# Decays written to DRAM in several copies, and read back with neighbouring partitions on different copies

## The edit

The own decays are stored four times, by one DMA whose source repeats; the prefix decays twice, by two DMAs. The loads then read partition p from copy p mod 4 (mod 2 for the prefix), with the repeat as the outermost dimension. The queue waits for three stores. The table of PSUM banks is also another one, with the same order of fills.

```diff
--- before.py
+++ after.py
@@ -33,6 +33,8 @@
 WARM = (10, 2)
 RING = 5
 
+OWN_COPIES, PRE_COPIES = 4, 2
+
 FT = -(-FFALL // P)
 MT = INTER // P
 MBLK = INTER // 512
@@ -64,18 +66,18 @@
     [(("xr", 0), 0), (("xr", 1), 1), ("xn", 2), ("dt", 3), (("x", 0), 4), (("x", 1), 5), (("x", "bc"), 6), ("gate", 7),
      ("cum", 0), (("x", 2), 1), (("x", 3), 2), (("g", 0), 3), (("up", 0), 4), (("x", 4), 7), (("xt", 0, PRE), 0),
      (("xt", 0, OWN), 5), (("z", 1), 1), (("z", 0), 6), (("x", 5), 0), (("z", 2), 5), ("eye", 2), ("sb", 7), (("x",
-     6), 6), (("z", 3), 3), (("xt", 1, PRE), 7), (("xt", 1, OWN), 5), (("x", 7), 4), (("g", 2), 0), (("up", 2), 1),
-     (("cy", 0), 7), (("g", 1), 3), (("up", 1), 5), (("cy", 1), 0), (("xt", 2, PRE), 6), (("xt", 2, OWN), 3), (("y",
-     0), 5), (("y", 1), 4), (("ht", 0), 7), (("cy", 2), 6), (("g", 3), 3), (("up", 3), 7), (("xt", 3, PRE), 0),
-     (("xt", 3, OWN), 5), (("g", 4), 3), (("up", 4), 1), (("y", 3), 6), (("y", 2), 0), (("ht", 3), 5), (("cy", 3), 3),
-     (("ht", 2), 4), (("ht", 1), 1), ("op", 7), ("ssq", 0), ("down", 3), (("x1t", 0), 6), (("x1t", 1), 1), (("mg", 0),
-     4), (("mu", 0), 0), (("mg", 1), 7), (("mht", 1), 6), (("mht", 0), 1), (("mu", 1), 5), (("mdown", 0), 3),
-     (("mdown", 1), 4), (("mht", 2), 6), (("mht", 3), 1)])
+     6), 6), (("z", 3), 3), (("xt", 1, PRE), 7), (("xt", 1, OWN), 5), (("x", 7), 4), (("g", 2), 1), (("up", 2), 3),
+     (("cy", 0), 0), (("g", 1), 7), (("up", 1), 1), (("cy", 1), 5), (("xt", 2, PRE), 6), (("xt", 2, OWN), 7), (("y",
+     0), 1), (("y", 1), 4), (("ht", 0), 0), (("cy", 2), 6), (("g", 3), 7), (("up", 3), 0), (("xt", 3, PRE), 5),
+     (("xt", 3, OWN), 1), (("g", 4), 7), (("up", 4), 3), (("y", 3), 6), (("y", 2), 5), (("ht", 3), 1), (("cy", 3), 7),
+     (("ht", 2), 4), (("ht", 1), 3), ("op", 0), ("ssq", 5), ("down", 7), (("x1t", 0), 6), (("x1t", 1), 3), (("mg", 0),
+     4), (("mu", 0), 5), (("mg", 1), 0), (("mht", 1), 6), (("mht", 0), 3), (("mu", 1), 1), (("mdown", 0), 7),
+     (("mdown", 1), 4), (("mht", 2), 6), (("mht", 3), 3)])
 FILLS = {key: (bank, sum(b == bank for _, b in FILL_ORDER[:n])) for n, (key, bank) in enumerate(FILL_ORDER)}
 assert len(FILLS) == len(FILL_ORDER)
 
 
-def build(nc, x, wx, wgu, wz, wd, wo, mi, mo, pack_a_in, pack_b_in, pack_c_in, decay_rows, out):
+def build(nc, x, wx, wgu, wz, wd, wo, mi, mo, pack_a_in, pack_b_in, pack_c_in, own_rows, pre_rows, out):
     with ExitStack() as ctx:
         def sb(name, shape, dt=F32):
             return ctx.enter_context(nc.sbuf_tensor(name, shape, dt))
@@ -274,17 +276,17 @@
 
             def load_decays(n):
 
-                sp.wait_ge(decays_out, 2 * 16)
+                sp.wait_ge(decays_out, (1 + PRE_COPIES) * 16)
                 heads = slice(n * HEADS // 2, (n + 1) * HEADS // 2)
                 sp.dma_start(m[:, n * GROUPS // 2:(n + 1) * GROUPS // 2, :, :].rearrange("p d h t -> p (d h t)"),
-                             decay_rows[0, heads, :].rearrange("h t -> (h t)").partition_broadcast(P)).then_inc(decays_in[n], 16)
+                             own_rows[:, heads, :].rearrange("c h t -> c (h t)").partition_broadcast(P // OWN_COPIES)).then_inc(decays_in[n], 16)
 
             def load_carried():
-                sp.wait_ge(decays_out, 2 * 16)
+                sp.wait_ge(decays_out, (1 + PRE_COPIES) * 16)
                 for a in range(2):
                     heads = slice(a * HEADS // 2, (a + 1) * HEADS // 2)
                     sp.dma_start(cp[HD * a:HD * a + HD, :, :].rearrange("p j t -> p (j t)"),
-                                 decay_rows[1, heads, :].rearrange("h t -> (h t)").partition_broadcast(HD)).then_inc(carried_in, 16)
+                                 pre_rows[:, heads, :].rearrange("c h t -> c (h t)").partition_broadcast(HD // PRE_COPIES)).then_inc(carried_in, 16)
 
             def load_wo(half):
                 tiles = slice(half * CT // 2, (half + 1) * CT // 2)
@@ -743,9 +745,10 @@
                 reached(act, "first_zeroed")
                 made(act.activation(decay_t.rearrange("h s t -> h (s t)")[:, 1:2 * P], pb[0:HEADS, P + 1:3 * P], ACT.Exp), "decay_t_ready")
                 reached(act, "decay_t_ready")
-                act.dma_start(decay_rows[0], decay_t[:, 0, :]).then_inc(decays_out, 16)
-
-                act.dma_start(decay_rows[1].rearrange("(a j) t -> j a t", a=2), decay_t[:, 1, :]).then_inc(decays_out, 16)
+                act.dma_start(own_rows.rearrange("c h t -> h c t"), decay_t[:, 0, :].unsqueeze(1).to_broadcast([HEADS, OWN_COPIES, P])).then_inc(decays_out, 16)
+
+                for c in range(PRE_COPIES):
+                    act.dma_start(pre_rows[c].rearrange("(a j) t -> j a t", a=2), decay_t[:, 1, :]).then_inc(decays_out, 16)
                 is_free(act.activation(carry[:], pb[:, 0:HEADS], ACT.Exp), "cum")
 
             def place_bc():
@@ -1282,7 +1285,8 @@
     args = [nc.dram_tensor(n, w.shape, mybir.dt.from_np(w.dtype), kind="ExternalInput").ap() for n, w in feeds[0].items()]
     out = nc.dram_tensor("out_tokens", (P, HID), F32, kind="ExternalOutput").ap()
 
-    decay_rows = nc.dram_tensor("decay_rows", (2, HEADS, P), F32, kind="Internal").ap()
-    build(nc, *args, decay_rows, out)
+    own_rows = nc.dram_tensor("own_rows", (OWN_COPIES, HEADS, P), F32, kind="Internal").ap()
+    pre_rows = nc.dram_tensor("pre_rows", (PRE_COPIES, HEADS, P), F32, kind="Internal").ap()
+    build(nc, *args, own_rows, pre_rows, out)
     r = run_bass_kernel_spmd(nc, feeds, core_ids=list(range(CORES)))
     return np.stack([r.results[core]["out_tokens"] for core in range(CORES)]).reshape(BATCH, SEQ, HID)
```

## What the kernel has to compute

```python
def step(h, inp):
    x_t, dt_t, B_t, C_t = inp
    dA = jnp.exp(A[None, :] * dt_t)              # one decay per head (32) and token (128 per half)
    dBx = dt_t[..., None, None] * x_t[..., None] * B_t[:, None, None, :]
    h = dA[..., None, None] * h + dBx
    y = jnp.einsum('bhps,bs->bhp', h, C_t) + D_param[None, :, None] * x_t
    return (h, y)
...
x = x + s * silu(ffn(xn))                        # s: the Mamba-2 layer and its MLP
```

## Where the time went without the edit

| | |
|---|---|
| time, median of 3 (lowest to highest) | 90.26 us (89.92 to 90.69) |
| the profiled execution | 90.31 us, span 88.5 us on the slowest core, number 3 |
| spans of the eight cores | 87.5, 85.3, 85.5, 88.5, 88.0, 85.5, 86.3, 86.0 us |
| busy share of the span | TensorE 94%, VectorE 61%, ScalarE 55%, GpSimd 47% |
| chain that ended last | TensorE 89%, DMA 4%, VectorE 3% |
| read from HBM | 18.75 MB |
| ScalarE between the decays and its next activation, L749 (issue of the two stores) | 1.1 us |

### Its profile

One profiled execution on the slowest core, in us unless ns is written; L12 is line 12 of the kernel. 1 busy time (PEld: TensorE's weight loads), 2 busy tenths in 40 slices (PEclk: granted clock), 3 DMA queues, 4 the chain that ended last, 5 costly groups with the idle time before them and its releaser, 6 DMA issues.

```text
span 88.5 us, 1549 instructions; the slowest of 8 cores (85.3 to 88.5 us)
## 1 busy us (share of the span) xinstructions
PE 83.2 (94%) x511; PEld 67.1 (76%) x511; DVE 53.6 (61%) x125; ACT 48.6 (55%) x115; POOL 41.6 (47%) x40
## 2 busy tenths in 40 slices
PE   3968999999999999999999999999999999999970
PEld 1316978898899989987689875998898887445960
DVE  2065070999999699999999996655912020030331
ACT  2313325949999999968915759878700041305210
POOL 0040500880096589456999999579602021400000
PEclk9999999999999999999999999999999999999999
DMA  0979999996079998999999999999997000000002
GB/s 15 298 142 246 298 324 377 313 294 251 19 222 254 276 233 293 300 207 225 185 364 430 348 308 312 318 343 321 359 333 307 4 0 11 0 0 0 0 0 59
DMA packets 4407, 19.01 MB, mean 215 GB/s; under 512 B 496, under 2 KB 1456, under 8 KB 3248
## 3 DMA queue, kind: packets, MB, share of 16 engines
q1 hardware_dynamic: 4016, 18.64, 69.5%
q10 hardware_dynamic: 384, 0.28, 1.0%
HBM read 18.75 MB, written 0.16 MB: 214 GB/s over the span
## 4 chain that ended last, share of the span: by engine, by line
PE 89%; DMA 4%; DVE 3%; POOL 1%; issue 1%; DVEq 0%
PE bank L1019 13%; PE bank L1009 8%; PE bank L1079 8%; PE bank L1119 8%; PE bank L1102 7%; PE bank L983 7%; PE bank L1057 4%; PE bank L1031 4%; PE bank L1047 4%; DMA x_sb<-in_x 4%; PE bank L975 4%; PE bank L1135 4%; PE bank L976 3%; PE bank L977 3%; PE bank L1067 2%; PE bank L1092 2%
## 5 line engine op out<-in xcount | busy, mean ns | idle before, releaser
L353 DVE SCALAR_TENSOR_TENSOR acc<-bank,pack_b,acc 128x255 f32<-128x255 f32 (+2 forms) x36 | 15.0, 473 | 3.1 <-ACT acc L647 2.3
L1019 PE MATMUL bank<-wgu_sb,xr 128*128 128x352 f32 x40 | 12.7, 459 | 0.0
L856 POOL TENSOR_TENSOR acc<-acc,last_tap 128x506 f32<-128x506 f32 x6 | 7.6, 1271 | 9.0 <-DVE acc L353 9.0
L865 POOL TENSOR_TENSOR wx_lo<-wx_sb,wx_hi 128x512 fp32r<-128x512 f32 x6 | 7.6, 1277 | 5.9 <-ACT wx_hi L721 5.9
L647 ACT ACTIVATE acc<-bank,pack_b 128x256 f32<-128x256 f32 x16 | 8.9, 571 | 2.2 <-PE bank L983 2.1
L871 POOL TENSOR_TENSOR m<-m,s_own 128x512 f32<-128x512 f32 x8 | 10.1, 1276 | 0.0
L1019 PEld LDWEIGHTS bank<-wgu_sb,xr 128*128 128x128 f32 x40 | 7.2, 190 | 3.2
L369 DVE TENSOR_TENSOR_SCAN m<-m,bank 128x512 f32<-128x512 f32 x8 | 9.4, 1204 | 0.0
L1009 PE MATMUL bank<-xrT,wz_sb 128*128 128x128 f32 x64 | 7.6, 275 | 0.0
L1009 PEld LDWEIGHTS bank<-xrT,wz_sb 128*128 128x128 f32 x64 | 7.4, 192 | 0.0
L975 PE MATMUL bank<-xrT_hi,wx_hi 128*128 128x256 f32 x24 | 7.4, 308 | 0.0
(11 more groups left out here) (130 smaller groups left out, 164.4 us busy)
## 6 DMA issues: line engine op xcount, KB each, us to landing
wgu_sb<-in_wgu SPq DMA_DIRECT2D x5, 704.0 KB, 11.2
wz_sb<-in_wz SPq DMA_DIRECT2D x2, 1024.0 KB, 14.0
m<-decay_rows SPq DMA_DIRECT2D x2, 1024.0 KB, 11.5
wo_sb<-in_wo SPq DMA_DIRECT2D x2, 1024.0 KB, 24.2
mi_sb<-in_mi SPq DMA_DIRECT2D x2, 1024.0 KB, 25.5
wd_sb<-in_wd SPq DMA_DIRECT2D x1, 1792.0 KB, 22.0
wx_sb<-in_wx SPq DMA_DIRECT2D x3, 512.0 KB, 10.0
cp<-decay_rows SPq DMA_DIRECT2D x2, 512.0 KB, 17.8
```

Of the source, the lines that this page charges most:

```text
L353: ins = dve.scalar_tensor_tensor(a, pb[:, jj * SEQ:jj * SEQ + SEQ - s], conv_w[:, tile, TAPS - 1 - s:TAPS - s], a, ALU.mult, ALU.add)
L1019: ins = pe.matmul(pb[:, 0:BLK], xnT[:, k, :], w[:, gu, k, :], start=(k == 0), stop=(k == KH - 1))
```

## Expected

The prediction took TensorE to bound the kernel, with the later stores and loads absorbed by VectorE's slack and nothing gained from quicker loads: 90.26 + 0 to 0.2 us, so 90.3 us, range 89.4 to 91.2 us.

## Measured

Run time went up by 3.4%.

The changed kernel takes 92.77 us (92.42 to 93.13); the kernel before, run beside it, 90.09 us. The ratio is 1.034, 95% interval 1.022 to 1.046: slower by about 3 us. (In some executions, whatever the kernel, cores of one die run at a mean granted clock of 0.85 to 0.87; a ratio leaves out these and all that lie over 1.5% above the kernel's fastest, while a median takes in every execution, so the two need not agree.) The spans of the eight cores were 87.5, 85.3, 85.5, 88.5, 88.0, 85.5, 86.3 and 86.0 us before, and are 90.6, 87.2, 90.6, 88.9, 89.8, 86.9, 86.4 and 88.5 us after. Cores 0 and 2 are now the slowest; core 3, on which the rows of before were read, grew by 0.4 us alone.

The account below looks back on a forecast made before the run.

Parts of the forecast that it names:

- TensorE bounds the kernel, and waits for no load or scan: Decay stores, loads and scans: TensorE runs without a gap up to the decay matrices' first use at 46.37 us.
- a slack of 1.0 us: Before `heads_out`: VectorE's expert product ends at 45.35 us, TensorE wants the bank it frees at 46.37 us.
- A third issue costs ScalarE 0.55 us: ScalarE's decay stores: one more DMA issue costs about 0.55 us, passes on to VectorE and stays below its slack.
- The first load is issued near 24.3 us: First load of `m`: issued near 24.3 instead of 23.30 us, after the third issue and larger stores.
- Spread copies may make the reads quicker: Loads of `m`: if the spread source quickens reads by 1 us or more, the later issue is paid back.
- The new bank table counts as nothing: PSUM banks: the new table keeps the order of fills, so it is counted as nothing.
- The way to a slower end: Stores land 2 us later, reads no quicker, VectorE 2 us late, TensorE waits 1 us at `heads_out`: 91.3 us.

## Afterwards

### Why the prediction was wrong

The kernel became slower by 3.4% (1.022 to 1.046), 92.77 us, where 90.3 us, 89.4 to 91.2, was predicted.

The main cause is that the larger and more numerous stores make the decays land later, so that the two loads of the decay matrices' tile `m` are issued and land later: the first is issued at 24.66 us instead of 23.40 us in the mean of the cores, and at 25.63 instead of 24.21 us on the last one. VectorE's scans then wait for them, 4.8 us on core 2 where they had waited 0.5 us, and TensorE waits for VectorE. With nothing but a later load, issued at 24.91 us in the mean, the old kernel slowed down by 1.3% (0.3 to 2.4%) by its four shortest executions; the other six of ten took 93.02 to 94.73 us, as long as the changed kernel or longer. In the eleven executions that were traced, of all kernels tried, those up to 91.34 us have no core on which the scans waited over 3.6 us, and those from 92.31 us on have one with 4.5 us or more. With the loads of `m` released by the own store alone the changed kernel took 90.97 us beside 89.68 us, 2.1% (0.3 to 3.8%), which does not tell it from the changed kernel.

The second cause is the time that ScalarE is held at issuing three stores, 2.57 us for 1.76 us. TensorE's wait for the first SiLU, the activation of the convolved tiles that ScalarE computes behind the stores, grew from 0.7 to 1.6 us in the mean. With three stores of 16 KB each, no extra copies of the own decays, ScalarE was held 2.95 us, the first load was issued at 24.03 us in the mean, and the loss was 1.6% (0.5 to 2.7%). With two stores, the own one four-fold, the load was as late (24.07 us), and there was no loss (1.000, 0.994 to 1.006). So the third issue seems to cost something of its own: at most the 1.6%, of which 0.7% may be the new bank table, as only the first of these two kernels had it.

Point by point:

- **TensorE bounds the kernel, and waits for no load or scan.** This is the step that failed. The prediction read it, and a slack of 1.0 us before TensorE needs what VectorE frees, on core 3, the slowest core of the kernel before. That core is late before it comes to the stores: ScalarE reaches the stores at 18.31 us, on the others at 14.5 to 14.9 us. As its stores landed sooner (4.1 us for 6.9 to 8.0 us), its first load was issued at 23.30 us, like theirs, and VectorE found the data there at 32.03 us. On core 0 before, scans waited 1.55 and 1.00 us for the loads, and TensorE 0.4 us at the very product to which the prediction gave 1.0 us of slack; on core 4 before, a scan waited 3.03 us and TensorE 1.7 us. There was no slack there. Core 2, which grew most, had a little: its scans waited 0.5 us and TensorE did not; but its first load moved by 2.4 us, from 23.26 to 25.62 us. Cores 0 and 2 are the slowest now. Core 3 itself did what was predicted: 88.5 to 88.9 us.
- **A third issue costs ScalarE 0.55 us.** It cost 0.81 us in the mean. The 0.55 us is half of the 1.1 us of two issues on core 3, the least of the eight cores; their mean was 1.76 us. The prediction also said that it is absorbed. TensorE had been waiting for the first SiLU on seven cores already, 0.4 to 1.2 us, and that wait grew by 0.9 us in the mean.
- **The first load is issued near 24.3 us.** The prediction added 1.0 us to core 3's 23.30 us. There it was 24.01 us; in the mean of the cores the load moved by 1.26 us, on core 2 by 2.4 us and on core 6 not at all. The mean size is fair; its effect was read off the wrong core, and the spread between the cores was left out.
- **Spread copies may make the reads quicker.** They did not: 10.6 us to landing in the mean of the cores, 10.2 us before. With all partitions reading copy 0, and all stores kept, it was 10.5 us, and the kernel took 93.40 us beside 89.31 us.
- **The new bank table counts as nothing.** Alone it cost 0.7% (0.2 to 1.2%). With the old table in the changed kernel the time stayed at 93.43 us beside 89.68 us, so the loss does not need it.
- **The way to a slower end** that was named, late stores, late scans, TensorE waiting at `heads_out`, is in the main what happened, with a price of 91.3 us that is 1.5 us too low. It took VectorE's lateness less a slack of 1.0 us, of which the late cores had little or nothing. It also left out other waits: at `heads_out` TensorE stood only 0.3 us on core 2, and 1.6 us earlier on, before a product of the convolved tiles whose bank VectorE frees late, 1.7 us for ScalarE, and 1.4 us before a product whose weights are queued behind the first load of `m`.

What stays open: the parts do not add up. The four-fold own store alone cost nothing (1.000, 0.994 to 1.006), and with the new table 3.0% (1.0 to 5.0%), while the new table is not needed in the full change. That a slack takes in the first 0.7 us of lateness and then ends would give such a sum, and the clean parting by the scans' wait fits it; but this is argued. Which share the new table has when the loads are late is open for the same reason. Nor was a kernel tried with both ScalarE's hold and the lateness taken away.

The Trainium skill, "DMA: Bandwidth & Descriptors", section "Issuing engines are not separate DMA queues", says that the sequencer's time at initiating a DMA is usually small relative to the DMA. Here three issues held ScalarE for 2.57 us, next to landings of 7.1 to 8.9 us on the seven cores that issued near 14.8 us: smaller than the DMAs, but not small for an engine that others wait for.

### What to carry to other kernels

Read slack on every core, not on the slowest one alone: the slowest can be the one with the most slack at the place that a change touches, and the end goes to whichever core has none. Which core that is changes between executions: in the four of the changed kernel the slowest were cores 0 and 2, then 7, 7 and 4. A round trip through DRAM between a producer and a scan is priced by when its last store lands, so copies added to the store side must win more on the reads than they cost there; measure first that the reads are slow because they share a source. And a DMA issue belongs on an engine that nobody is waiting for; no run here moved it to another one.

### What the runs showed of the hardware

A small store did not land soon while loads were queued. In the kernel before, the stores of 16 KB took 6.9 to 8.0 us from issue to landing on the seven cores that issued them near 14.7 us, with the DMA engines 85 to 92% busy from 14.5 to 22.5 us, and 4.1 us on core 3, which issued them at 18.3 us. The profile's times for stores that share a semaphore are rough: it gives the 64 KB store of the changed kernel 7.1 to 7.8 us on these seven cores, and 8.0 to 10.1 us over all eight where that store had a semaphore of its own. That small stores land late beside the loads agrees with the Trainium skill, "DMA: Bandwidth & Descriptors", section "Issuing engines are not separate DMA queues", by which DMAs of all issuers interleave on them.

The cores go in pairs. Before and after, in each of the pairs 0 and 1, 2 and 3, 4 and 5, 6 and 7, the core that issues its first load of `m` later (each counted from its own start) also spends longer at issuing the second. Over the eleven traces it is so in 40 of 44 pairs. Cores 4 and 5 of the kernel before, the second load:

```profile
25.36 2.05 SPq L279 DMA_DIRECT2D m<-decay_rows  x1
```

```profile
23.93 0.49 SPq L279 DMA_DIRECT2D m<-decay_rows  x1
```

Core 4's first scan then waited 3.03 us and core 5's not at all. So a store that lands a little later on one core may cost more than its own lateness; no run tested it. The Trainium skill, "HBM Reference", section "Specifications (TRN2)", says that the two cores of a domain share its bandwidth. The pairing agrees with it; that the bandwidth is what is short here, no run shows.

A wait may cost clock as well. On core 0 after, TensorE did nearly nothing from 22.00 to 23.30 us, having been busy 1.33 of the 2 us before. The windows (us, us, busy time of TensorE, weight loads, VectorE, ScalarE and GpSimd, granted clock, DMA share, GB/s):

```profile
22.00:23.30 1.30, 0.01 (x1) 0.04 (x1) 1.30 (x4) 1.30 (x3) 0.75 (x1) 1.00 0.61 225
23.30:24.50 1.20, 1.20 (x9) 1.20 (x10) 1.20 (x3) 1.20 (x4) 1.20 (x2) 0.79 0.33 125
24.50:26.00 1.50, 1.50 (x9) 1.50 (x8) 1.50 (x3) 1.50 (x5) 1.18 (x2) 0.50 0.05 17
26.00:28.00 2.00, 2.00 (x14) 2.00 (x13) 2.00 (x6) 1.95 (x7) 0.65 (x1) 0.65 0.00 0
```

The granted clock fell to 0.50, which is 1.2 GHz, and the 32 small products of L1012 took 4.98 us there; on core 2, where the clock stayed at 1.00, they took 3.57 us. That the wait brought the clock down is not shown: core 2 had waited 1.7 us at the same place. The DMA engines, in the same rows, stood still from 26.00 to 28.00 us although the first load had been issued at 25.63 us.
